# Extra rows of a graph attention made during attention and loaded by the experts, with the experts' VectorE chain one step earlier

## What was changed

The term `ge / denom * gV + ee / denom * bev` (the tile `kt`) was made by ScalarE and VectorE at the head of each expert's chain; now both make it 14 and 17 steps after a block's end in the attention, into a tile that shares its place with `uT`, and it is stored in DRAM and loaded with the block's other results. The last block's rows are made in expert 0. The sum of the attended input is kept in the PSUM bank that holds the product, and both halves `q` have a bank of their own. The chain's pieces stand one step `j` earlier in the experts' programs, and GpSimd's deviations stand between its low weights. In the last block, VectorE centres three tiles in two steps. Most of the last block's pieces move two or three steps later.

```diff
+        kt_out = nc.alloc_sbuf_tensor_at("kt_out", [P, TG, D], fp32, offset=uT_at)
...
+        def centred_in(t):
+            y = t - LAG + AHEAD
+            if y < LAST:
+                return [y] if y >= 0 else []
+            i = y - LAST
+            return [z for z in range(LAST + 3 * i // 2, LAST + 3 * (i + 1) // 2) if z < TILES]
...
+                    sp.dma_start(kt[:, :, :], kt_dram[n]).then_inc(kt_loaded, 16)
...
+                    ended = ends_block(t - 20)
+                    if ended is not None and ended < BLOCKS - 1:
+                        sp.wait_ge(kt_ready, 4 * ended + 4)
+                        sp.dma_start(kt_dram[ended], kt_out[:, :, :]).then_inc(kt_stored, 16)
...
                     for j in range(HB - WLEFT, HB):
                         low_weights(e, j)
+                        if n < E and j < HB - 1:
+                            deviations(n, j - HB + WLEFT)
                     if n < E:
-                        deviations(n, 0)
-                        deviations(n, 1)
...
-                    nc.vector.tensor_tensor_reduce(out=dotted[:, 0], in0=mxt[:, :], in1=wg_b[:, :], scale=1.0, scalar=0.0,
+                    nc.vector.tensor_tensor_reduce(out=mt_ps[:, D:2 * D], in0=mxt[:, :], in1=wg_b[:, :], scale=1.0, scalar=0.0,
...
+                    dve.wait_ge(extra_dotted, 8 * n + 2 * j + 1)
...
-                        nc.vector.scalar_tensor_tensor(out=kt[:, tt], in0=bev_b[:, :], scalar=coef4[:, 2, tt:tt + 1], in1=kt[:, tt],
+                        nc.vector.scalar_tensor_tensor(out=kt_out[:, tt], in0=bev_b[:, :], scalar=coefs[:, 2, tt:tt + 1], in1=kt_out[:, tt],
...
-                    dve.wait_ge(kt_ready, 4 * n + tt + 1)
+                    dve.wait_ge(kt_loaded, 16 * n + 16)
...
-                    nc.vector.tensor_tensor(xa[:, :, qs], ap_ps[:, :].rearrange("p (k c) -> p k c", k=KD), xa[:, :, qs],
-                                            ALU.add).then_inc(xa_ready, 1)
+                    nc.vector.tensor_tensor(bank[:, :], bank[:, :], xa[:, q, :], ALU.add).then_inc(xa_ready, 1)
...
-                    low(xT_lo[:, n % 2, :, qs], xa[:, :, qs], xT_hi[:, n % 2, :, qs], xtlo_ready)
+                    low(xT_lo[:, n % 2, :, qs], (ap_ps, vp_ps)[q][:, :].rearrange("p (k c) -> p k c", k=KD), xT_hi[:, n % 2, :, qs], xtlo_ready)
...
-                    if i in (12, 13):
-                        normalise(0, i - 12)
-                    if i == 16:
+                    if i in (14, 16):
+                        normalise(0, (i - 14) // 2)
+                    if i == 18:
                         low_normed(0, 0)
...
+                        if n < E and j == 4:
+                            low_normed(n, 0)
                         if n < E and j == 5:
-                            low_normed(n, 0)
-                        if n < E and j == 6:
                             attended(n, 0)
                             low_normed(n, 1)
...
+                        if e == 0 and j == 7:
+                            extra_rows(BLOCKS - 1)
                         if n < E:
                             if j == 0:
-                                extra_rows(n)
-                            if j == 1:
                                 combine(n, 0)
                                 combine(n, 1)
                                 residual(n, 0)
                                 moments(n, 0)
...
-                    y = t - LAG + AHEAD
-                    if 0 <= y < TILES:
+                    for y in centred_in(t):
                         centre(y)
...
+                    ended = ends_block(t - 17)
+                    if ended is not None:
+                        extra_rows(ended)
...
-                    act.wait_ge(u_loaded, 48 * n + 48)
...
+                    act.wait_ge(coef_ready, 3 * n + 3)
+                    act.wait_ge(u_stored, 32 * n + 32)
                     for tt in range(TG):
-                        nc.scalar.activation(kt[:, tt], gvc_b[:, :], ACT.Copy, scale=coef4[:, 1, tt:tt + 1]).then_inc(ktg_ready, 1)
+                        nc.scalar.activation(kt_out[:, tt], gv_b[:, :], ACT.Copy, scale=coefs[:, 1, tt:tt + 1]).then_inc(ktg_ready, 1)
...
                         if n < E:
-                            if j == 1:
+                            if j == 0:
                                 project(n, 0)
                                 project(n, 1)
-                            if j == 2:
+                            if j == 1:
                                 project(n, 2)
                                 project(n, 3)
-                            if j == 4:
+                            if j == 3:
                                 turn_normed(n, 0)
                                 turn_first(n, 0)
-                            if j == 5:
+                            if j == 4:
                                 attend(n, 0)
                                 turn_normed(n, 1)
```

More of the change, by code:

```diff
@@ L68, in gnn_moe_kernel @@
     wlo_dram = scratch("wlo_scratch", (P, 4, KD, D))
-    gv_dram = scratch("gv_scratch", (P, D))
+    kt_dram = scratch("kt_scratch", (BLOCKS, P, TG, D))
     ctx = ExitStack()
@@ L137, in gnn_moe_kernel @@
         mxt = rings("mxt", [P, D])
-        dotted = rings("dotted", [P, 2, D])
+        gv_b = rings("gv_b", [P, D])
+        bev_b = rings("bev_b", [P, D])
         flow_at = q_at + 8 * SLOT + 4 * CH * 2 + 2 * SLOT + 3 * D * 4
@@ L229, in gnn_moe_kernel @@
                              "attc_done", "attg_ready"))
-        wlv_ready, whi_ready, wlo_ready, w_stored, row_ready, rows_stored = (
-            sem(n) for n in ("wlv_ready", "whi_ready", "wlo_ready", "w_stored", "row_ready", "rows_stored"))
+        wlv_ready, whi_ready, wlo_ready, w_stored, row_ready = (
+            sem(n) for n in ("wlv_ready", "whi_ready", "wlo_ready", "w_stored", "row_ready"))
         q_loaded = [sem(f"q_loaded{i}") for i in range(2)]
@@ L306, in group @@
                         sp.dma_start(wgv_in[:, :, :], kblocks(wgv)).then_inc(wg_loaded, 16)
-                        for dst, row in ((gv_b, bgv), (wes_b, wes)):
+                        for dst, row in ((gv_b, bgv), (bev_b, bev), (wes_b, wes)):
                             sp.dma_start(dst[:, :], row.partition_broadcast(P)).then_inc(rows_loaded, 16)
@@ L428, in _ @@
                     nc.vector.tensor_scalar(xbar_c[:, k], share[:, :], xtotal[:, k:k + 1], None, ALU.mult).then_inc(xbar_ready, 1)
-                dve.wait_ge(rows_loaded, 16 * 5)
+                dve.wait_ge(rows_loaded, 16 * 6)
                 dve.wait_ge(attc_done, 1)
@@ L629, in gnn_moe_kernel @@
         xn = spent("xn", [P, TG, D])
-        xa = spent("xa", [P, KD, CH])
+        xa = spent("xa", [P, 2, CH])
         nT_hi = spent("nT_hi", [P, KD, RUN], fp32r)
@@ L647, in gnn_moe_kernel @@
         x1_here = results("x1_here", [P, TG, D])
-        u_loaded, mt_loaded, x_loaded, b_loaded, w_back, gv_back, rows_back = (
-            sem(n) for n in ("u_loaded", "mt_loaded", "x_loaded", "b_loaded", "w_back", "gv_back", "rows_back"))
+        u_loaded, mt_loaded, x_loaded, b_loaded, w_back, rows_back = (
+            sem(n) for n in ("u_loaded", "mt_loaded", "x_loaded", "b_loaded", "w_back", "rows_back"))
         w_late = sem("w_late")
@@ L653, in gnn_moe_kernel @@
         out_stored = [sem(f"out_stored{i}") for i in range(2)]
-        (ehi_ready, elo_ready, mthi_ready, mtlo_ready, ktg_ready, kt_ready,
+        (ehi_ready, elo_ready, mthi_ready, mtlo_ready, ktg_ready, kt_ready, kt_stored, kt_loaded,
          proj_done, comb_ready, vp_taken, resm_ready, x1_ready) = (sem(n) for n in (
-             "ehi_ready", "elo_ready", "mthi_ready", "mtlo_ready", "ktg_ready", "kt_ready",
+             "ehi_ready", "elo_ready", "mthi_ready", "mtlo_ready", "ktg_ready", "kt_ready", "kt_stored", "kt_loaded",
              "proj_done", "comb_ready", "vp_taken", "resm_ready", "x1_ready"))
@@ L728, in first_loads @@
                         load_turned(0)
+                    if t == TILES + 6:
+                        sp.wait_ge(pall_ready, freed(4))
+                        sp.dma_start(kt[:, :, :], kt_dram[0]).then_inc(kt_loaded, 16)
                     if t == TILES + 5:
                         sp.dma_start(w_hi[:, WLV:WEV + 1].bitcast(fp32), whi_dram[:, WLV:WEV + 1]).then_inc(w_back, 16)
-                    if t == TILES + 6:
-                        sp.dma_start(gvc_b[:, :], gv_dram).then_inc(gv_back, 16)
-                        sp.dma_start(bev_b[:, :], bev.partition_broadcast(P)).then_inc(rows_back, 16)
                     if t == TILES + 7:
@@ L798, in _ @@
                         if e == 0:
+                            sp.wait_ge(kt_ready, 4 * BLOCKS)
+                            sp.dma_start(kt_dram[BLOCKS - 1], kt_out[:, :, :]).then_inc(kt_stored, 16)
+                            sp.wait_ge(kt_stored, 16 * BLOCKS)
                             sp.wait_ge(u_stored, 32 * BLOCKS)
@@ L870, in beside @@
                         low_masked(0)
```

(81 more changed lines are left out.)

19 lines of the change are left out of this document (2 added, 17 removed).

## The computation

```python
x_bar = jnp.mean(x, axis=0, keepdims=True)
lQ, lK, lV = masked_x @ Wlq, x @ Wlk, x @ Wlv + blv
gV, eV = x_bar @ Wgv + bgv, masked_x @ Wev + bev
local_scores = jnp.where(adj_matrix, lQ @ lK.T * scale, -1e9)
...
res = le / denom @ lV + ge / denom * gV + ee / denom * eV
x = x + jnp.maximum(res, masked_x)
...
normed = (xf - mu) / jnp.sqrt(var + 1e-05) * ln_g + ln_b
x_attn = normed @ attn_w.T + attn_b + xf
h = gelu(x_attn_of_expert @ fc1_w[e].T + fc1_b[e])
y = h @ fc2_w[e].T + fc2_b[e]
out = gelu(y @ next_w.T + next_b)
```

## Where the time went without the edit

| what | value |
| --- | --- |
| median of three runs | 1170.17 us |
| the profiled execution's own time, and its span | 1168.52 us, 1166.7 us |
| busy in the span: TensorE, VectorE, GpSimd, ScalarE | 92%, 78%, 62%, 47% |
| 200 to 860 us (mostly attention): TensorE busy, granted clock | 642.86 of 660 us, 0.99 |
| 1000 to 1020 us (experts): TensorE busy, VectorE busy, granted clock | 19.13, 16.92 of 20 us, 1.00 |
| 1020 to 1040 us (experts): TensorE busy, VectorE busy, granted clock | 17.34, 16.09 of 20 us, 0.91 |
| 800 to 805 us (last block): TensorE busy | 1.78 of 5 us |

### One profiled run, no edit

How to read it: one execution, slowest core, us unless ns; L and a number is a source line. 1 busy time by engine, 2 the same in 40 slices (tenths; PEclk the granted TensorE clock), 3 DMA queues, 4 the chain that set the end, 5 groups by cost and what they waited for, 6 DMA issues and landing times.

```text
span 1166.7 us, 16094 instructions
## 1 busy us (share of the span) xinstructions
PE 1076.9 (92%) x5060; PEld 892.6 (77%) x5060; DVE 914.6 (78%) x1545; ACT 550.7 (47%) x963; POOL 722.5 (62%) x715
## 2 busy tenths in 40 slices
PE   4569999999999999999999999988799899989997
PEld 3447788888888888888888888866678777878876
DVE  6967988788788788888888788857587788778863
ACT  3540053444444444444344444464746656564663
POOL 4547486687677677677678767664554545453441
PEclk8888999999999999999999999999989999999998
DMA  7995234443443354343443444385563544454311
GB/s 244 314 312 181 72 102 140 139 154 126 143 161 127 131 165 138 132 159 124 144 165 119 128 151 138 118 298 182 183 221 97 187 147 151 139 186 148 118 55 54
DMA packets 101540, 180.61 MB, mean 155 GB/s; under 512 B 10193, under 2 KB 42066, under 8 KB 101202
## 3 DMA queue, kind: packets, MB, share of 16 engines
q1 hardware_dynamic: 101458, 179.61, 46.1%
HBM read 143.75 MB, written 27.44 MB: 147 GB/s over the span
## 4 chain that ended last, share of the span: by engine, by line
PE 66%; DVE 17%; ACT 4%; issue 4%; POOL 1%; DMA 1%; SPq 0%; DVEq 0%; ACTq 0%; POOLq 0%
PE u_ps L1396 18%; PE s_ps L50 11%; PE s_ps L52 10%; PE s_ps L51 10%; PE u_ps L1403 9%; DVE h_lo L1017 3%; DVE kt L1025 2%; DVE xn L1065 2%; DVE x_next L1048 1%; DVE comb L1035 1%; DVE xf L1065 1%; DVE scores L944 1%; DVE cst L1053 1%; DVE resm L1045 1%; PE u_ps L50 1%
## 5 line engine op out<-in xcount | busy, mean ns | idle before, releaser
L828 POOL TENSOR_TENSOR p_lo<-p_all,p_hi 128x512 fp32r<-128x512 f32 x247 | 323.2, 1309 | 196.6 <-PE u_ps L1403 124.7
L1203 ACT ACTIVATE p_hi<-scores 128x512 fp32r<-128x512 f32 x256 | 161.8, 632 | 423.7 <-DVE scores L934 421.7
L1396 PE MATMUL u_ps<-p_hi,v_in 128*128 128x512 f32 x1024 | 278.2, 394 | 7.9 <-ACT p_hi L1203 5.1
L944 DVE TENSOR_TENSOR scores<-s_ps,bias 128x512 f32<-128x512 f32 x256 | 175.9, 687 | 111.0 <-PE s_ps L52 109.1
L1396 PEld LDWEIGHTS u_ps<-p_hi,v_in 128*128 128x128 f32 x1024 | 191.1, 189 | 49.0 <-DMA v_in<-v_scratch 6.0
L50 PE MATMUL s_ps<-q_hi,lnT_hi 128*128 128x512 f32 x512 | 201.8, 394 | 7.5 <-POOL q_lo L833 7.1
L51 PE MATMUL s_ps<-q_lo,lnT_hi 128*128 128x512 f32 x512 | 200.4, 391 | 0.0
L52 PE MATMUL s_ps<-q_hi,lnT_lo 128*128 128x512 f32 x512 | 200.3, 391 | 0.0
L821 POOL TENSOR_SCALAR bias<-adj 128x512 f32<-128x512 uint8 x256 | 163.9, 641 | 24.1 <-DVE scores L944 22.3
L934 DVE TENSOR_TENSOR scores<-scores,mb_ps 128x512 f32<-128x512 f32 x256 | 171.9, 677 | 0.8 <-PE mb_ps L1420 0.8
L958 DVE TENSOR_TENSOR kept_ps<-kept_ps,scores 128x512 f32<-128x512 f32 x232 | 162.2, 699 | 7.9
(11 more groups left out here) (178 smaller groups left out, 1714.0 us busy)
## 6 DMA issues: line engine op xcount, KB each, us to landing
v_in<-v_scratch SPq DMA_DIRECT2D x128, 512.0 KB, 3.7
adj<-in_adj SPq DMA_DIRECT2D x64, 256.0 KB, 3.6
raw<-in_wffn SPq DMA_DIRECT2D x32, 512.0 KB, 4.7
v_scratch<-vst SPq DMA_DIRECT2D x8, 1024.0 KB, 5.2
xg<-in_x SPq DMA_DIRECT2D x8, 512.0 KB, 5.5
mg_raw<-in_mxT SPq DMA_DIRECT2D x16, 256.0 KB, 3.6
q_scratch<-q_out SPq DMA_DIRECT2D x16, 256.0 KB, 5.1
q_raw<-q_scratch SPq DMA_DIRECT2D x8, 512.0 KB, 4.7
```

What stands on the lines that cost most here:

```text
L828: nc.gpsimd.tensor_tensor(out=p_lo[:, y % 2], in0=p_all[:, y % 2], in1=p_hi[:, y % 3].bitcast(fp32), op=ALU.subtract).then_inc(plo_ready, 1)
L944: nc.vector.tensor_tensor(scores[:, t % SLOTS], s_ps[t % 3][:, :], bias[:, t % 2], ALU.add).then_inc(masked, 1)
L1203: nc.scalar.activation(p_hi[:, y % 3], scores[:, y % SLOTS], ACT.Exp, scale=SCALE).then_inc(phi_ready, 1)
L1396: nc.tensor.matmul(u_ps[d][:, :], v_in[:, i % VRING, x % 2, at:at + P], p_hi[:, x % 3], start=k == 0 and part == 0, stop=False)
```

## Timing with the edit

The edit saved 1.5% of the run time.

The changed kernel takes 1151.4 us (median of four, 1150.79 to 1154.27) against 1170.62 us for the kernel before in the same comparison: a ratio of 0.9849, 95% interval 0.983 to 0.9869: 1.5% faster. The profiled execution is the longest of the four, 1154.27 us with a span of 1152.5 us, and that of the kernel before, 1168.52 us, is shorter than its median.

A forecast was written before the change was run, and what follows sets the result against it. TensorE was taken to bound attention and to have little idle time in the experts. Terms: 14 (experts) + 5 (last block) - 1 (attention) - 2 (first projection) = 16 us gained; forecast 1154 us, range 1139 to 1167.

The forecast's parts named there:

- The wait shrinks to about 1.2 us, not to vanish: Experts: TensorE's 2.7 us wait for the low half of the turned tokens was to shrink to about 1.2 us.
- The slow matmuls behind each wait, priced at 1.3 us: Experts: each wait costs about 1.3 us more over a dozen 256-column matmuls at 0.21 us, not 0.12; these become fewer.
- 10 to 20 us in the experts, likeliest 14: Experts: shorter wait and fewer slow matmuls were to gain 1.5 to 3 us for each of seven experts.
- The first expert's projection, priced at 2 us: Expert 0: projection asked for before its low operand exists, a loss of about 2 us.
- The step forward of the chain: Experts: TensorE asks for the low half one step of twelve 512-column matmuls sooner, 2.8 us.
- About 5 us from the last block's order: Last block: centring in advance and normalising two steps later should give back about 5 us of TensorE's waits behind VectorE.
- Attention, 1 us: Attention: four scalings, four additions and a store in each of seven blocks, extra scores waiting for each other; 1 us allowed.
- The forecast's way to a slower kernel: Attention: VectorE bursts of about 4 us delay masking beyond three score banks, earlier projections only move experts' wait; 1176 us.

## Looking back

### Why the total was right and several terms were not

**Main cause.** The kernel is faster because the four additions of the extra rows no longer stand at the head of VectorE's chain in each expert. With four additions of that form put back and nothing else changed, the kernel took 1188.1 us in place of 1151.4, and the wait was back at 3.4 us; with the chain's step forward undone and the rows still out, it took 1141.0. TensorE's wait for the low half of the turned tokens, 2.7 us in each expert before, is gone from the third expert on, and an expert takes 36.2 us there in place of 41.2.

**"The wait shrinks to about 1.2 us, not to vanish": wrong.** The prediction had VectorE's low half of the turned tokens 4.3 us sooner; it was 6.5. The 3.7 us of additions and 0.6 for one other low half, `h_lo`, were right; what I left out is that the operations behind them would run in less time. The sum `x_next` took 1.66 us before and 0.69 after, the second pair of normalised tiles, `xf`, 1.68 and 0.72; in the timelines they no longer fall together with GpSimd's work. VectorE's average over a group shows it too: `x_next` 1177 ns before, 692 after. The Trainium skill, on the page "SBUF — State Buffer", section "Who interferes with whom", says that a VectorE instruction with two SBUF inputs contends with a GpSimd instruction that reads SBUF. The trace agrees: the same subtraction of the attended input's halves took 1.72 us on average with both inputs in SBUF and 0.68 with one of them in PSUM, beside the same GpSimd work (one of them 1.78 and 0.68 us, each begun half a microsecond behind GpSimd's `e_lo` of 1.7 us), and 1.31 on average when the sum alone was put back into SBUF.

**The slow matmuls behind each wait, priced at 1.3 us: about right, but not all that went.** The dozen 256-column matmuls behind the wait and the four transposes after them took 3.24 us before and 1.79 after, 1.5 us less, with the granted clock of an expert going from 0.96 to 1.00 of full speed. I had expected a part of them to stay, as a part of the wait would. TensorE's busy time fell by more, from 37.67 to 35.41 us for the same matmuls; the other 0.8 us an expert, small gaps between matmuls elsewhere, stood in no term of mine, and their cause stays open.

**"10 to 20 us in the experts, likeliest 14": mis-sized, and spread wrongly.** Five experts gained 24.3 us, 4.9 each, not seven with 2 each: the whole wait of 2.7 us in place of 1.5 of it, and the slow matmuls and small gaps just named. The second expert gained nothing: VectorE waits 2.07 us there for a save of the tokens, which the sync engine issues only after it has stored the last block's rows, made at the end of the first expert. With these rows made three steps sooner, the second expert took 36.2 us in place of 41.4, and the whole 1146.3. I had not followed the sync engine's order. It bites only together with the step forward: with the chain at its old steps and the rows where they were, the second expert took 36.5 us.

**The first expert's projection, priced at 2 us: too small.** The first expert lost 6.1 us. TensorE reaches its projection before GpSimd has made the low operand and stands 5.2 us (2.9 in the kernel before); the totals of the last block, for which VectorE waits ahead of its own first piece, come behind that projection, so the next one waits 2.5 us more. With that projection alone put back by a step, the first expert took 45.2 us in place of 50.2, though 1.1 us of it came back in the second.

**The step forward of the chain** I saw only as a shrinking of the gain. With it undone, the kernel took 1141.0 us, 10.4 less: the later experts gain only 0.3 us each by it once the rows have gone, and it puts the first two experts' pieces ahead of what they wait for, which costs 13.3.

**"About 5 us from the last block's order": right in itself, not in the sum.** With the old order the kernel took 1156.5 us, 5.1 more, and the block 3.9 more. But the block as a whole gained only 0.3 us against the kernel before, so something else in the change costs about as much. TensorE's waits for the values grew from 2.0 to 5.4 us there; that one more load of 512 KB ahead of them in the queue is the reason is not shown.

**Attention, 1 us: right.** The stretch with the seven blocks' extra rows takes 0.6 us more, though VectorE is busier (83.3 of 100 us from 400 to 500 us, 81.0 before): TensorE, busy 100 of these 100 us in both kernels, sets the pace. The forecast's way to a slower kernel, that bursts on VectorE hold up the masking, didn't come about.

**Not foreseen:** the first score comes 3.2 us later, and 2.2 to 3.2 us later in all six kernels made from the changed one. No run isolated that; its cause stays open.

So the total of 1151.4 us lies 2.6 us from the 1154 predicted by luck: errors cancelled. The medians are 19.2 us apart, the traces 14.2, where the sum had 16. In the traces: five experts 10 us better than priced for all, against 4 us more in the first expert, 5 us less in the last block, and 3 us at the start that no term had.

### What to carry to other kernels

When a fixed run of one engine ends in a wait of another, first take work out of the run; asking for its result sooner as well uses up the slack that this made, and in the first rounds it can put a consumer ahead of its operand. Price a TensorE wait with the slow matmuls behind it (here 1.5 us on a wait of 2.7), and a VectorE run by what GpSimd does beside it. When work is moved into another stage, follow the order of the DMA queue's program as well: a store late in one round can hold up a save that the next round waits for.

### What the runs showed of the hardware

Four VectorE additions of one form on 128x256 took 3.77 us in the kernel before and 2.72 when they were put back. The same `x_next` addition, with both inputs in SBUF, took 1.66 us beside a GpSimd instruction and 0.69 without; a subtraction with one input in PSUM took 0.68 beside one. A TensorE wait of 2.7 us was followed by six microseconds at 0.72 of the full clock, in which twelve 256-column matmuls came 0.21 us apart in place of 0.12; in the changed kernel, where an expert has one wait of 0.8 us, the granted clock was 1.00 throughout.
